# Two linear layers and the norm between them in one block, with GpSimd and VectorE splitting h in rings of four tiles

## What was changed

`linear1`, `norm1` and `linear2` become one function `linear` with one block.

- W1 is loaded during the first aggregation, behind the adjacency stores, into the adjacency slot that is free by then. W2 is loaded at the block's start.
- W1's split is in two halves: ACT makes the first half of `w_hi`, then `u_hi` of step 0, then the second half; VectorE likewise. TensorE starts when the first half is there.
- W2's high and low parts are made by GpSimd during the first layer, |W2| by ACT in step 2 (an `Abs` activation), the bound from gamma and beta by VectorE at the start.
- The bound's product is 4 matmuls with the bound as the stationary operand (one row of 256 out), so that one maximum along the row replaces a maximum, a transpose and a maximum. It waits for the last evacuation of layer 1. `aff_a1` and `aff_b1` come before the scale.
- In layer 2 ACT normalizes four tiles at a time (128x512, the four instructions spread over the first two tiles of a group), and 128x256 for the first two pairs. GpSimd writes `h_hi` with one copy of 128x512 for a tile, VectorE `h_lo` with one subtraction of 128x512. Both rings hold four tiles (`HR = 4`).
- The last store of seven tiles is split into four and three.

The core of the diff (what is removed are the three functions printed above):

```diff
+HR = 4
...
             for q in range(3):
                 sp.wait_ge(a.s_kept[q], 16 * len(range(q, NADJ, 3)))
+                if q == 0:
+                    sp.wait_ge(a.s_dense, 1 + max(i for i in range(nd) if PLACE[i] % 3 == 0))
+                    sp.dma_start(m.w1_raw[:, :, :], args.w1t.rearrange("(k p) f -> p k f", p=P)).then_inc(m.s_w1raw, 16)
...
+    h_hi, h_lo = take("h_hi", [P, HR, KI, P], F32R), take("h_lo", [P, HR, KI, P], F32R)
+    h_all = m.at("h_all", m.r1, [P, 2, (m.r3 - m.r1) // 4], F32)[:, :, 0:2 * NP_].rearrange("p a (b n) -> p a b n", b=2)
+    four = lambda h, q: h[:, q, :, :].rearrange("p (a b) n -> p a b n", b=2)
+    HALVES = [(q * IC // 2, (q + 1) * IC // 2) for q in range(2)]
+    STORES = [(t, t + 7) for t in range(0, NT - 7, 7)] + [(NT - 7, NT - 3), (NT - 3, NT)]
...
         @block.gpsimd
         def _(pool):
             pool.memset(mh[:, :], -0.5).then_inc(s_mh, 1)
+            pool.wait_ge(s_raw2, 16)
+            pool.tensor_copy(w2_hi[:, :, :], raw2[:, :, :]).then_inc(s_w2hi, 1)
+            pool.wait_ge(s_w2hi, 1)
+            pool.tensor_tensor(w2_lo[:, :, :], raw2[:, :, :], w2_hi[:, :, :].bitcast(F32), ALU.subtract).then_inc(s_w2lo, 1)
+            for sem in m.early:
+                pool.sem_clear(sem)
             pool.wait_ge(s_mh, 1)
             pool.wait_ge(s_ve, 1)
             pool.tensor_tensor(rs[:, :], ve[:, :], mh[:, :], ALU.pow).then_inc(s_rs, 1)
+            def step(i, q, k, n):
+                if n is None or n >= HR:
+                    pool.wait_ge(s_r, k + 2)
+                    pool.wait_ge(s_mm2, i + (1 + 2 - HR))
+                else:
+                    pool.wait_ge(s_r, n // 2 + 1)
+                pool.tensor_copy(four(h_hi, q), h_all[:, :, :, bass.ds(i * P, P)]).then_inc(s_hhi, 1)
+            walk2(pool, step)
...
         @block.vector
+            w_low(0)
+            low(0, 0)
+            w_low(1)
+            ...
+            walk1(dve, step1)
+            link(stats(NSB - 1))
             for f in range(KI):
                 last = dve.bn_aggr(mv[:, f, :], m.stats1[:, f, :, :].rearrange("p a b -> p (a b)"))
             link(last)
             dve.tensor_scalar(ve[:, :], mv[:, :, 1], EPS, None, ALU.add).then_inc(s_ve, 1)
             dve.wait_ge(s_bp, 1)
+            link(dve.tensor_reduce(one[:, 0:1], m.ps[:1, 4, 0:C], AX.X, ALU.max))
+            dve.wait_ge(s_rs, 1)
+            link(dve.tensor_tensor(m.aff_a1[:, :], m.bn_g1[:, :], rs[:, :], ALU.mult))
+            link(dve.tensor_tensor(tmp[:, :], mv[:, :, 0], m.aff_a1[:, :], ALU.mult))
+            dve.tensor_tensor(m.aff_b1[:, :], m.bn_b1[:, :], tmp[:, :], ALU.subtract).then_inc(s_aff, 1)
...
+            def split(i, q, n):
+                if n is None or n >= HR:
+                    dve.wait_ge(s_mm2, i + (1 + 2 - HR))
                 dve.wait_ge(s_hhi, i + 1)
+                dve.tensor_tensor(four(h_lo, q), h_all[:, :, :, bass.ds(i * P, P)], four(h_hi, q).bitcast(F32), ALU.subtract).then_inc(s_split, 1)
+            def step2(i, q, k, n):
+                if n is None or n + 1 < NT:
+                    split(i + 1, (q + 1) % HR, None if n is None else n + 1)
+                if n is None or n >= 1:
+                    table_low(i - 1, (q - 1) % HR)
...
         @block.scalar
+            def step2(i, q, k, n):
+                if q < 2 and (n is None or n - q + HR < NT):
+                    last = relu(i + (HR - q), P * (HR if n is None else min(HR, NT - (n - q + HR))), (2 * q, 2 * q + 1))
+                    if q == 1:
+                        last.then_inc(s_r, 1)
+                if n is None or n >= 1:
+                    table_high(i - 1, (q - 1) % HR)
+            act.wait_ge(s_aff, 1)
+            for t in (0, 2):
+                relu(t, 2 * P, range(KI)).then_inc(s_r, 1)
+            walk2(act, step2)
+            table_high(NT - 1, (NT - 1) % HR)
...
         @block.tensor
+            walk1(pe, step1)
+            pe.wait_ge(s_h, 2 * (NSB - 1) + 4)
+            pe.wait_ge(s_bnd, 1)
+            pe.wait_ge(s_wabs, 1)
+            for k in range(KI):
+                last = pe.matmul(m.ps[:1, 4, 0:C], bnd[:, k:k + 1], wabs[:, k, :], start=k == 0, stop=k == KI - 1)
+            last.then_inc(s_bp, 1)
```

More of the change, by code:

```diff
@@ L1245, in _ @@
             s_again(sp)
[L1248 to L1355, removed]
@@ L1364, in chain_on, with linear @@
     return link
-def norm1(nc, m, a):
+def linear(nc, m, a):
     take = Place(m, m.work)
[L1371 to L1374, removed]
+    w_hi, w_lo = take("w1_hi", [P, KC, IC], F32R), take("w1_lo", [P, KC, IC], F32R)
+    u_hi, u_lo = take("u_hi", [P, 2, KC, SB], F32R), take("u_lo", [P, 2, KC, SB], F32R)
     mv, ve, mh = take("n1_mv", [P, KI, 2], F32), take("n1_ve", [P, KI], F32), take("n1_mh", [P, KI], F32)
@@ L1507, in _, with w_high @@
-            low(NT - 1, (NT - 1) % 4)
+            walk2(dve, step2)
+            table_low(NT - 1, (NT - 1) % HR)
         @block.scalar
         def _(act):
-            def relu(pair, width):
-                for f in range(KI):
-                    h = h_of[f // 2][:, f % 2, bass.ds(pair * 2 * P, width)]
+            act.sem_inc(s_h, 4)
+            act.wait_ge(s_raw, 16)
+            def w_high(q):
+                f0, f1 = HALVES[q]
+                act.activation(w_hi[:, :, f0:f1], raw[:, :, f0:f1], ACT.Copy).then_inc(s_whi, 1)
@@ L1531, in _, with step1 @@
+            for t in (0, 2):
+                relu(t, 2 * P, range(KI)).then_inc(s_r, 1)
+            walk2(act, step2)
+            table_high(NT - 1, (NT - 1) % HR)
         @block.tensor
         def _(pe):
-            pe.sem_inc(s_mm, 2)
-            def step(pe, i, q, pair, n):
+            pe.sem_inc(s_mm, 4)
+            pe.wait_ge(s_wlo, 1)
+            def step1(s, par, n):
+                pe.wait_ge(s_ulo, s + 1)
+                for q in range(2):
+                    if q == 1 and n == 0:
+                        pe.wait_ge(s_wlo, 2)
+                    pe.wait_ge(s_h, 2 * s + (q + 1))
+                    for f in (2 * q, 2 * q + 1):
+                        for t, (w, u) in enumerate(((w_hi, u_hi), (w_lo, u_hi), (w_hi, u_lo))):
+                            for k in range(KC):
+                                last = pe.matmul(m.ps[:, 4 * par + f, 0:SB], w[:, k, f * P:(f + 1) * P], u[:, par, k, :],
+                                                 start=t == 0 and k == 0, stop=t == 2 and k == KC - 1)
+                    last.then_inc(s_mm, 1)
```

202 lines of the change are left out of this document (100 added, 102 removed).

## The program it belongs to

```python
def _gcn_conv(x, W, row, col, n_nodes):
    xl = x @ W.T
    ...
    return jax.ops.segment_sum(xl[row] * norm[:, None], col, num_segments=n_nodes)

h = _gcn_conv(x, W1, row, col, n_nodes)      # 256 -> 512 features
h = jax.nn.relu(_batchnorm(h, g1, b1))       # mean and variance over the nodes
h = _gcn_conv(h, W2, row, col, n_nodes)      # 512 -> 256 features
h = _batchnorm(h, g2, b2)
return jax.nn.relu(h + res)
```

## The kernel as it stood

| | us |
|---|---|
| median of 3 runs | 1857.0 (1855.56 to 1859.79) |
| profiled execution, its time | 1859.56 |
| profiled execution, its span | 1857.8 |
| PE busy in the span | 1579.0 (85%) |
| DVE busy | 1178.6 (63%) |
| ACT busy | 971.2 (52%) |
| POOL busy | 936.2 (50%) |

### Profiler output for the unedited kernel

The page is one execution under the profiler, slowest core; times in us unless marked ns, Lnnn a source line. Parts: engine busy times, 40 slices in busy tenths (PEclk is TensorE's granted clock), DMA queues, the critical chain, the costliest instruction groups (busy, mean ns, idle before and its releaser), DMA issues. The chain is left out here.

```text
span 1857.8 us, 36775 instructions
## 1 busy us (share of the span) xinstructions
PE 1579.0 (85%) x11153; PEld 1182.1 (64%) x11154; DVE 1178.6 (63%) x4511; ACT 971.2 (52%) x2001; POOL 936.2 (50%) x989
## 2 busy tenths in 40 slices
PE   0229999999999896989999999975888839999996
PEld 0215666666666696856656555655777728899995
DVE  6478888888886377932234344337788965656663
ACT  0555555555554355832334222228888837766773
POOL 5747677777777000047777777723133332333433
PEclk9999999999999897999999999989999969999998
DMA  8546566666666000478999999837500021111110
GB/s 248 164 138 214 193 208 208 209 208 208 209 208 208 12 0 32 148 260 309 299 314 313 336 321 313 291 122 231 195 34 34 32 75 33 48 47 46 48 47 15
DMA packets 152562, 305.72 MB, mean 165 GB/s; under 512 B 26099, under 2 KB 107989, under 8 KB 144638
## 3 DMA queue, kind: packets, MB, share of 16 engines
q1 hardware_dynamic: 104354, 191.99, 29.6%
q0 software_dynamic: 41744, 105.90, 18.1%
q10 hardware_dynamic: 6348, 6.40, 1.1%
HBM read 212.02 MB, written 99.68 MB: 168 GB/s over the span
## 5 line engine op out<-in xcount | busy, mean ns | idle before, releaser
L1165 POOL DMA_INDIRECT grows<-table_dram,gsrc x680 | 657.9, 967 | 337.3 <-issue 309.0
L1099 PE MATMUL ps<-table,adj 128*128 128x512 f16 x2842 | 707.1, 381 | 5.7 <-PEq L1466 5.7
L1099 PEld LDWEIGHTS ps<-table,adj 128*128 128x128 f16 x2842 | 389.7, 142 | 169.3 <-issue 12.1
L856 ACT ACTIVATE adj<-ps 128x490 f16<-128x490 f32 (+1 forms) x390 | 223.5, 573 | 182.3 <-PE ps L841 178.2
L1893 ACT ACTIVATE hf<-ps,b1f,unscale 128x256 f32<-128x256 f32 (+1 forms) x424 | 233.4, 562 | 119.6 <-PE ps L1864 95.8
L1864 PE MATMUL ps<-xt_hi,fw_parts 128*128 128x256 f16 (+1 forms) x1696 | 255.4, 274 | 5.5 <-DVE xt_lo L1907 5.3
L828 DVE TENSOR_SCALAR oh_k<-iota_k,keyrem 128x246 f16<-128x246 f16 x780 | 237.8, 309 | 0.0
L1925 DVE SCALAR_TENSOR_TENSOR h_lo<-hf,beta,h_hi 128x256 f16<-128x256 f32 (+1 forms) x424 | 190.1, 482 | 70.0 <-ACT h_hi L1888 64.3
L827 DVE TENSOR_SCALAR oh_r<-iota_r,keyrem 128x128 f16<-128x128 f16 x780 | 214.9, 278 | 26.6 <-PE ps L841 21.6
L1048 PE MATMUL ps<-grows,oh_g 128*128 128x512 f16 x680 | 167.1, 380 | 18.0 <-DMA grows<-table_dram,gsrc 18.0
L1864 PEld LDWEIGHTS ps<-xt_hi,fw_parts 128*128 128x128 f16 x1696 | 162.4, 98 | 26.2 <-DVE xt_lo L1907 5.4
(11 more groups left out here) (354 smaller groups left out, 2228.8 us busy)
## 6 DMA issues: line engine op xcount, KB each, us to landing
adj_dram<-adj SPq DMA_DIRECT2D x30, 1568.0 KB
adj<-adj_dram SPq DMA_DIRECT2D x30, 1568.0 KB, 8.2
cv_raw<-fwd SPq DMA_DIRECT2D x64, 256.0 KB, 5.5
table_dram<-table SPq DMA_DIRECT2D x14, 896.0 KB, 4.1
grows<-table_dram,gsrc POOLq DMA_INDIRECT x680
wd_dram<-cv_parts SPq DMA_DIRECT2D x32, 256.0 KB, 5.1
wd<-wd_dram SPq DMA_DIRECT2D x4, 2048.0 KB, 16.8
in_rows<-sorted_rows SPq DMA_DIRECT2D x56, 129.5 KB, 2.1
```

The costliest lines, as they stand in the source:

```text
L856: act.activation(m.adj[:, q % 3, d0:d0 + wide, :].rearrange("r d c -> r (d c)"), m.ps[:, n % 3, 0:wide * NT], ACT.Copy).then_inc(a.s_adj, 1)
L1099: last = pe.matmul(acc, adj[:, :, c], table[:, c, :], start=c == 0, stop=c == NT - 1)
L1165: pool.indirect_dma_start(m.grows[:, n % GR, j, :], None, m.table_dram, bass.IndirectOffsetOnAxis(ap=m.gsrc[:, g, part * BT + j:part * BT ...
```

## Forecast, written ahead of the run

Prediction: the norm is a chain of waits, and layer 2 is bound by VectorE with TensorE 11% behind. Gains of 4.3 + 8.5 + 11.3 + 1.0 = 25.1 us off 1857.0 give 1831.9, said as 1832, range 1826 to 1843.

## Measured

New time over old: 0.987, so faster.

The changed kernel takes 1834.4 us (median of four runs, 1833.4 to 1835.1) where the kernel before takes 1857.2 (1855.6 to 1859.8): a ratio of 0.987, 95% interval 0.9855 to 0.9883, or 22.8 us less. The forecast was 25.1 less. The profiled execution took 1834.3 with a span of 1832.5.

The account below looks back on a forecast made before the run.

Parts of the forecast that it names:

- Step 1: Start of layer 1: early W1 load and halved split bring the first matmul sooner; 4.3 us in the sum.
- Step 2: Norm, last statistics to layer 2's first matmul: shorter chain of 8.7 us, gain 9.0 less 0.5, so 8.5.
- a collision at the first tile: Layer 2's first tile: copy and subtraction meeting there takes 0.5 us off the norm's gain.
- upper end of 7: Norm: upper bound in us for the bound product's eight records, 2.5 taken; at 7 it would be 3.8 late.
- Step 3: Layer 2: casts move to GpSimd, TensorE becomes last at 1.43 us a tile; 84.5 falls to 73.2, gain 11.3.
- the term for collisions: Layer 2: GpSimd copy and VectorE subtraction excluding each other cost 0.03 us a tile, 49 x 0.03 = 1.5.
- the mild form of rival (a): Layer 2: collisions hold the pace at 1.60 us, it lasts 80.2, kernel 1839; chance 0.19 shared with (c).
- (a): Layer 2: VectorE meets a copy in every tile, 1.78 us a tile, 89 in all, kernel 1848; chance 0.07.
- Step 4: Tail before the second aggregation: smaller last store gains between 0 and 2.3 us, 1.0 taken.
- (b): Layer 2: slow GpSimd rounding copy; break-even at copy 1.29, tile 1.97; at copy 1.6 kernel 1872 us; chance 0.05.
- (c): Layer 1's start or norm: W1 load not early or bound's product late, 4 us less, 1836; chance 0.19, shared.
- (d): Whole block: no collisions, wide activation at 0.6, shorter slow stretches, store wholly by size; kernel 1827 us; chance 0.11.

Follow-up runs that it names:

- Even activations: Changed kernel with one wide ACT activation a tile, the last of a group one tile earlier: 0.9848 of the kernel before.
- W1 late: Changed kernel with W1 loaded at the block's start again: 0.987 of the kernel before.
- fillers: Changed kernel plus 58 matmuls in the norm whose result nobody reads, 36 behind the bound's product and 22 behind the turn: 0.9844 of the kernel before.
- The halves on VectorE: Changed kernel with VectorE making casts and subtractions in two halves of 128x256, without GpSimd's cast: 0.9871 of the kernel before.
- The doubled cast: Changed kernel with a second GpSimd cast of 128x512 in each tile, into an unread buffer: 0.9883 of the kernel before.

## Afterwards

### Why the prediction was right, and where it missed

**Step 1, the start of layer 1 (4.3): right.** 4.5 measured. The start of the kernel, into which the load moved, was not longer for it, within its spread; being late would have cost 3.6, not 4.5.

**Step 2, the norm (8.5): right, part by part.** The chain was forecast at 8.7 and 0.5 for a collision at the first tile; it is 9.0 from `bn_aggr` on. The collision is there: the first two subtractions take 1.66 together, not 1.37. The bound's product is hidden, and at 1.89 cheaper than the 2.5 booked. Its upper end of 7 was a slip: eight records of twice the old one's length are 3.6, which would have been 0.4 late and not 3.8.

**Step 3, layer 2 (11.3): the bound right, the size off by 2.9.** TensorE became the bound as forecast, but the term for collisions, 49 times 0.03, was mis-sized. The step said that "ACT's bursts of two wide activations (1.4) delay a table half by less than the slack of a tile". They delayed something else: GpSimd's cast, and by it VectorE. Measured is (1.503 - 1.43) = 0.07 a tile, 3.6 us in 49 where 1.5 were booked (3.3 by the whole stretch, since the first and last tiles ran at 1.44). Even activations give 1.440 and leave 0.01. So the time lies between the forecast and the mild form of rival (a), whose mechanism this is: it had 7.0 us more for the collisions, and 1.8 to 2.1 came.

The rest is the clock. The first 3.7 us were booked slow, by the trace of before; in the changed kernel's trace they are 6.1, and (6.1 - 3.7) x 0.44 = 1.1 us more. That isn't layer 2's doing, since the same code had 2.9 with W1 late. Over the traces without fillers the slow stretch lasted 2.9 to 6.1 us and cost 1.3 to 2.7, so a forecast of this step can't be closer than 1.4. That the rest came so close to the sum is in part luck: step 4's 0.5 and step 1's 0.2 made up for a part of step 3's 2.9.

The reading of before was too simple as well. 1.60 was read off one tile and called VectorE's bound. The mean is 1.714, since each fourth tile took 2.05 (tiles start at 745.71 and at 747.76). There VectorE waited for a table half that ACT could make only behind a burst of four activations, from 743.27 to 745.35, and the next split came 0.44 late for it (the timeline of before):

```profile
745.25 0.46 ACT L1519 ACTIVATE table<-ps,dis 128x256 f32 x1
...
745.71 0.74 PE L1540 MATMUL ps<-w_hi,h_hi 128*128 128x256 f32 x4
...
746.00 0.48 DVE L1496 SCALAR_TENSOR_TENSOR table<-ps,dis,table 128x256 f32 x1 [0.34 <-ACT table L1519]
```
The total came out right all the same, as it was taken from the first and last matmul and not from the pitch. But the share of each edit was told wrong: of the 0.28 us a tile above TensorE's 1.43, VectorE's round was 0.17 and ACT's burst the other 0.11. The halves on VectorE agree with the first of these: with ACT's burst smaller they run at 1.593, nearly even.

**Step 4, the tail (1.0): 1.5.** The two bounds were 0 and 2.3, and the landing goes by size for the most part.

**The rivals.** (a) in full needed copy and subtraction to meet in every tile; the ring keeps them apart in two of four, and where they meet the loss is 0.37 to 0.44 on the subtraction, not 0.65. (b) fell by the cast's 0.61 to 0.68. The doubled cast shows also that (b)'s point was set too near: rows of 1.22 for two casts, near the 1.29 named, gave a pitch of 1.575 and not 1.97, because the exclusive part is shorter than the rows. A first sign of it was in the earlier trace rows: the instruction of 0.17 at 1478.96, taken as free of any copy, began 0.07 before the end of one of 128x256 in the same trace and wasn't held up. (c) fell in both halves. (d), more than forecast, came true of the store alone, and there in part (1.5 of 2.3). ACT's wide activation takes 0.76 and not 0.6; that collisions vanish needed the even activations, and that the slow stretches do, the fillers.

The second aggregation took the time it took before, within the spread given above.

**Left open.** Why the slow clock at the start of layer 2 ends after 2.9 us in one execution and after 6.1 in another. The ring of four and the wide activations weren't tried apart with VectorE's casts, so the 1.714 to 1.593 is told of both. Nor were the size of ACT's bursts and their lateness.

### What to carry to other kernels

Read a loop's pitch over a whole period of every engine's rhythm, not off one tile: a burst on an engine with slack to spare was the bound of every fourth tile before, and through GpSimd and VectorE of two in four after, and splitting the same work evenly gave 2.6 us of pitch where moving the casts to another engine had given 1.6. Where TensorE's granted clock falls in a chain of waits, cheap products in the gap can be worth more than what is left to shorten in the chain. And when untouched code spreads by 3 to 5 us, compare the stage between two events, not the span.

### What the runs showed of the hardware

- A GpSimd cast and a VectorE subtraction of 128x512, both from SBUF, hold each other up, but for less than their rows of 0.61 and 0.69: a cast takes 0.56 of a round, a subtraction 0.46, and a round of two casts and a subtraction took 1.575. The wait lies inside the instruction, which lasts longer (0.95 to 1.12 for a subtraction of 0.68), and shows as no idle time.
- GpSimd rounds to fp32r as fast as it copies: 128x512 in 0.61, 128x1024 in 1.04. With two inputs 128x1024 takes 2.39, where VectorE takes 1.23.
- ACT's activation with scale and bias per partition lasts 0.48 for 128 columns, 0.59 for 256 and 0.81 for 512; one behind the other they start 0.49 apart at 256 columns and 0.71 at 512.
- The granted clock fell in the norm's 9 us, in which TensorE had 0.58 us of work, and layer 2's first 28 matmuls took 6.1 us, 0.85 for four from the fifth on (the 1.2 GHz level) and not 0.48. With 58 fillers in the gap it did not fall.
